# Three transposes write their PSUM banks in order, and the copies out of PSUM reorder instead

## What was changed

Before, the transposes of `xn_turn` and `u_turn` write their PSUM bank with a stride of four elements, and the copies read and write in order. In `g_turn` each column goes to one of four runs of 32, a walk through PSUM with a stride of 32 elements. The change lets all three write in order. ScalarE's copies `xnT_out` and `u_out` and VectorE's subtraction `u_low` now write SBUF with a stride of four elements (16 bytes); `u_low` also reads its SBUF operand with that stride. `gT` becomes a plain row of 512 tokens, its copy has plain runs of 128, and `out_proj` loads its stationary matrix from `gT` with a stride of four elements. The number of instructions and their waits stay as they are.

```diff
-            gT = own("gT", [P, 2, NT, SEQ // NT])
+            gT = own("gT", [P, 2, SEQ])
...
-                eng.activation(xnT[:, par, :], bank(4), ACT.Copy).then_inc(S1["xnT"], 1)
+                eng.activation(xnT[:, par, :].rearrange("d (p r) -> d r p", r=NT),
+                               bank(4).rearrange("d (r p) -> d r p", r=NT), ACT.Copy).then_inc(S1["xnT"], 1)
...
-                eng.activation(uT[:, 0, PAD:], bank(7), ACT.Copy).then_inc(M["uT"], 1)
+                eng.activation(uT[:, 0, PAD:].rearrange("d (p r) -> d r p", r=NT),
+                               bank(7).rearrange("d (r p) -> d r p", r=NT), ACT.Copy).then_inc(M["uT"], 1)
...
-                w = P // NT
-                eng.activation(gT[:, :, :, c * w:(c + 1) * w],
-                               bank(5)[:, 0:2 * P].rearrange("e (j r p) -> e j r p", j=2, r=NT), ACT.Copy).then_inc(M["gT"], 1)
+                eng.activation(gT[:, :, c * P:(c + 1) * P], bank(5)[:, 0:2 * P].rearrange("e (j t) -> e j t", j=2),
+                               ACT.Copy).then_inc(M["gT"], 1)
...
-                eng.tensor_tensor(uT[:, 1, PAD:], bank(7), uT[:, 0, PAD:].bitcast(F32),
+                eng.tensor_tensor(uT[:, 1, PAD:].rearrange("d (p r) -> d r p", r=NT),
+                                  bank(7).rearrange("d (r p) -> d r p", r=NT),
+                                  uT[:, 0, PAD:].bitcast(F32).rearrange("d (p r) -> d r p", r=NT),
                                   ALU.subtract).then_inc(M["u_lo"], 1)
...
-                    mm = eng.transpose(bank(4)[:, r:SEQ:NT], xn[:, r, :], ident[:, :])
+                    mm = eng.transpose(bank(4)[:, r * P:(r + 1) * P], xn[:, r, :], ident[:, :])
...
-                    mm = eng.transpose(bank(7)[:, r:SEQ:NT], xn[:, r, :], ident[:, :])
+                    mm = eng.transpose(bank(7)[:, r * P:(r + 1) * P], xn[:, r, :], ident[:, :])
...
-                    mm = eng.transpose(bank(5)[:, j * P:(j + 1) * P].rearrange("e (r p) -> e p r", r=NT),
-                                       gn[:, c % 2, j * P:(j + 1) * P], ident[:, :])
+                    mm = eng.transpose(bank(5)[:, j * P:(j + 1) * P], gn[:, c % 2, j * P:(j + 1) * P], ident[:, :])
...
-                        mm = eng.matmul(bank(at)[:, r * D:(r + 1) * D], gT[:, j, r, :], outT[:, j, :], start=(j == 0),
+                        mm = eng.matmul(bank(at)[:, r * D:(r + 1) * D], gT[:, j, r:SEQ:NT], outT[:, j, :], start=(j == 0),
                                         stop=(j == 1))
```

## The program it belongs to

```python
x = x + attention(layernorm(x))   # q k^T softmax v, projection with bias
x = x + moe(layernorm(x))         # rms norm, 16 experts, top 4, swiglu
x = x + mamba2(layernorm(x))      # in-projection, causal conv of width 4, scan, gated norm, out-projection
x = x + moe(layernorm(x))
```

## Where the time went without the edit

| | before |
|---|---|
| median of 3 executions | 859.1 us (858.92 to 862.43) |
| the profiled execution | 858.92 us, span 857.2 us |
| granted TensorE clock, mean | 0.966 |
| busy: PE, DVE, ACT, POOL | 89%, 80%, 64%, 31% of the span |
| chain that ended last | PE 52%, DVE 18%, issue 15%, POOL 7%, ACT 5% |
| attention and preparation | about 0 to 150 us of the span |
| Mamba stage | about 345 to 660 us of the span |

### Profiler output for the unedited kernel

The page is one execution under the profiler, slowest core; times in us unless marked ns, Lnnn a source line. Parts: engine busy times, 40 slices in busy tenths (PEclk is TensorE's granted clock), DMA queues, the critical chain, the costliest instruction groups (busy, mean ns, idle before and its releaser), DMA issues.

```text
span 857.2 us, 14840 instructions
## 1 busy us (share of the span) xinstructions
PE 759.2 (89%) x3896; PEld 605.7 (71%) x3896; DVE 684.1 (80%) x1612; ACT 545.6 (64%) x934; POOL 266.1 (31%) x417
## 2 busy tenths in 40 slices
PE   6869998789999999787888878798787899999997
PEld 4657676668888887566766767676575688888886
DVE  3478888889999998586777878678756978999996
ACT  4455565788888887536545364554624778888885
POOL 2125353600111020144545455454545211011110
PEclk9999999899999999999899999999977999999999
DMA  8000000645554552000000000000003445655552
GB/s 235 2 1 3 5 2 16 219 170 178 189 188 180 190 184 98 1 1 1 0 2 3 2 3 1 3 0 2 2 1 133 163 163 191 210 190 201 190 193 73
DMA packets 29202, 76.95 MB, mean 90 GB/s; under 512 B 4867, under 2 KB 9438, under 8 KB 29150
## 3 DMA queue, kind: packets, MB, share of 16 engines
q1 hardware_dynamic: 28996, 76.36, 26.1%
q10 hardware_dynamic: 154, 0.00, 0.0%
HBM read 73.73 MB, written 2.62 MB: 89 GB/s over the span
## 4 chain that ended last, share of the span: by engine, by line
PE 52%; DVE 18%; issue 15%; POOL 7%; ACT 5%; POOLq 0%; DMA 0%; DVEq 0%; SPq 0%; ACTq 0%
PE ps L1490 7%; PE ps L1491 6%; PE ps L1492 6%; PE ps L1471 6%; PE ps L1472 6%; PE ps L1473 6%; DVE conv_acc L1141 3%; POOL rt_small L399 3%; DVE t L941 2%; DVE gram L1196 2%; DVE s_lo L1069 1%; PE ps L1326 1%; POOL g L510 1%; DVE xn L1088 1%; PE ps L1520 1%
## 5 line engine op out<-in xcount | busy, mean ns | idle before, releaser
L714 ACT ACTIVATE s_ring<-ps,b1T 128x512 f32<-128x512 f32 x256 | 172.7, 689 | 71.3 <-PE ps L1492 70.1
L1103 DVE SCALAR_TENSOR_TENSOR s_ring<-s_ring,top_col,r_all 128x1024 f32<-128x1024 f32 x128 | 174.8, 1366 | 38.3 <-ACT s_ring L714 36.8
L1069 DVE TENSOR_TENSOR s_lo<-s_ring,s_hi 128x1024 fp32r<-128x1024 f32 x128 | 164.2, 1283 | 0.0
L702 ACT ACTIVATE s_hi<-s_ring 128x1024 fp32r<-128x1024 f32 x128 | 134.4, 1050 | 2.9 <-DVE s_ring L1103 2.9
L1490 PE MATMUL ps<-ffn_hi,w_hi 128*128 (+1 forms) x256 | 105.2, 411 | 1.0 <-issue 1.0
L1471 PE MATMUL ps<-s_hi,w_hi 128*128 128x512 f32 x256 | 102.1, 399 | 1.4 <-DVE s_lo L1069 1.4
L1491 PE MATMUL ps<-ffn_lo,w_hi 128*128 (+1 forms) x256 | 102.5, 400 | 0.0
L1492 PE MATMUL ps<-ffn_hi,w_lo 128*128 (+1 forms) x256 | 102.5, 400 | 0.0
L1472 PE MATMUL ps<-s_lo,w_hi 128*128 128x512 f32 x256 | 101.8, 398 | 0.0
L1473 PE MATMUL ps<-s_hi,w_lo 128*128 128x512 f32 x256 | 101.6, 397 | 0.0
L451 POOL CAST rows_r<-rows_f 80x512 fp32r<-80x512 f32 x16 | 13.3, 830 | 260.8 <-DMA rows_f<-route_dram 260.8
(11 more groups left out here) (238 smaller groups left out, 1626.6 us busy)
## 6 DMA issues: line engine op xcount, KB each, us to landing
r_all<-route_dram SPq DMA_DIRECT2D x128, 512.0 KB, 3.9
out_dram<-X SPq DMA_DIRECT2D x8, 256.0 KB, 4.4
X<-in_L_attn_a_x_dram SPq DMA_DIRECT2D x1, 1792.0 KB, 9.0
rows_f<-route_dram SPq DMA_DIRECT2D x48, 32.0 KB, 2.5
w_rows<-in_L_ffn_mlp_w_dram SPq DMA_DIRECT2D x1, 1024.0 KB, 12.1
route_dram<-route_cols SPq DMA_DIRECT2D x64, 8.0 KB, 1.4
in_rows<-in_L_attn_b_W_in_dram SPq DMA_DIRECT2D x1, 384.0 KB
X<-in_L_attn_a_x_dram SPq DMA_DIRECT2D x1, 256.0 KB, 2.7
```

The lines of the kernel that those rows point to most:

```text
L702: eng.activation(s_hi[:, q % NR, :, :], s_ring[:, q % NR, :, :], ACT.Copy).then_inc(F["hi"], 1)
L714: eng.activation(s_ring[:, q % NR, e % 2, :], bank(e % 4), ACT.Silu, bias=b1T[:, e:e + 1], scale=ALPHA).then_inc(F["act"], 1)
L1069: eng.tensor_tensor(s_lo[:, q % NR, :, :], s_ring[:, q % NR, :, :], s_hi[:, q % NR, :, :].bitcast(F32), ALU.subtract).then_inc(F["lo"], 1)
L1103: eng.scalar_tensor_tensor(out=s_ring[:, q % NR, :, :], in0=s_ring[:, q % NR, :, :], scalar=top_col[:, 0:1], in1=r_all[:, q % NR, :, :], o ...
```

## On the chip

Change in run time: +1.4%.

| | before | after |
|---|---|---|
| median | 859.01 us (857.51 to 862.43, 4 executions) | 870.44 us (869.9 to 875.33, 4 executions) |
| the profiled execution | 858.92 us, span 857.2 us | 871.93 us, span 870.2 us |
| granted TensorE clock, mean | 0.966 | 0.966 |
| busy PE, DVE, ACT | 759.2, 684.1, 545.6 us | 770.9, 688.4, 553.1 us |

The ratio of after to before is 1.014, with a 95% interval of 1.0093 to 1.0187. The change costs 11.4 us. A ratio leaves out executions more than 1.5% above the fastest of their kernel, and a median does not.

The account below looks back on a forecast made before the run. The prediction took VectorE's own list of work to set the pace in the Mamba step. Transposes at -0.5 us and copies at +0.5 us came to near nothing, giving 859.3 us, range 855 to 867 us.

Parts of the forecast that it names:

- about 1.1 us of slack: In a Mamba step, the out-projection ends at 513.72 us, 1.1 us before VectorE's addition to X.
- the weight load of the out-projection: In a Mamba step, the out-projection's strided weight loads were taken to have 1.1 us of slack.
- at their old speed: ScalarE and VectorE walk SBUF at 16 bytes without slowing: the copy stays 0.60 us, the subtraction 0.68 us.
- the strongest way to the slower side: Out-projection: strided loads take twice as long, 3.9 instead of 1.95 us a step, about 7 us; with slower copies about 868 us.
- everything slower by more than 0.5%: Whole kernel: the outcome of a time more than 0.5% slower, given a chance of 21%.
- a second term: Copies into SBUF: likely +0.5 us; only VectorE's subtraction is close to the chain, 1.4 us if it grew by a quarter.
- 0.05 us to each group of four: Mamba and attention transposes: writing PSUM in order saves this per group, 1.6 us at most, likely -0.5 us.

## Review

### Why the prediction was wrong

The forecast was 859.3 us, no change, with 867 us as the upper end. The kernel took 870.44 us, ratio 1.014 (1.0093 to 1.0187).

**The main cause: the out-projection's weight load.** The change loads a stationary matrix of 128 x 128 float32 from SBUF at a stride of 16 bytes. One such load took 329 ns in the median instead of 192, and the 16 products of a Mamba step 3.89 us instead of 1.95. With only that load, the plain gT and its in-order transposes put into the kernel before, the time was 870.12 us (ratio 1.0124). With the whole change kept but that load in order again, it was 861.65 us (ratio 1.0044). Both together show it. In steps of the Mamba stage at a granted clock of 1.00 the strided load added 1.1 to 1.4 us, of about 1.5 to 1.8 us that the whole change added.

**How it reaches the end.** The forecast read about 1.1 us of slack between the end of the out-projection and VectorE's addition to X, and that was right: 1.94 us more of work left VectorE idle for 1.00 us in the trace of the kernel after, where it had not waited before. Over the eight additions the waits rose from 4.4 to 12.1 us, 7.7 us more. The Mamba stage grew by 10.0 us. The rest of that is about the size of what VectorE's slower subtraction adds (below).

**The step that failed.** The forecast put the weight load of the out-projection at no cost, hidden in its slack, because it took as the likely case that engines walk SBUF at a stride of 16 bytes "at their old speed", with no row that showed one operation of that kind. The case that came true was named as the strongest way to the slower side, with a load of twice the length, 3.9 us, about 7 us in sum and 868 us in all. Its price was nearly right: with the strided load alone the kernel took 867.79 us in an execution with a mean granted clock of 0.962, where the kernel before took 860.04 to 861.71 us, about 7 us less. Its weight was wrong: everything slower by more than 0.5% got 21%, and the range ended below 868 us.

**The copies.** This is a second term that was too small. The forecast took ScalarE's copy as unchanged, allowed VectorE's subtraction to grow by a quarter (1.4 us in sum) and entered +0.5 us for both. The copy grew from 597 to 1099 ns and the subtraction from 683 to 1072 ns. The copy had 2.5 us of slack before the subtraction begins. The subtraction had none: its 0.39 us in each of eight steps make 3.1 us (an estimate), and where the granted clock was 1.00 a step grew by 0.36 to 0.42 us whenever these two operations were slow. With the whole change kept and only the load in order, the ratio stood at 1.0044 (1.0004 to 1.0084), and at equal clock 3 to 4 us stayed (861.39 and 861.89 us at a mean clock of 0.967, against 857.11 and 858.68 us). With the copy and subtraction of uT and its transposes changed alone the kernel took 860.12 us, ratio 0.9993 (0.996 to 1.0027), which looks like nothing, but its clock was higher (median 0.970 against 0.962). At equal clock it took more: 860.34 us at 0.967 against 856.9 and 859.28. With the attention's copy changed alone it took 860.65 us, ratio 0.9982 (0.9927 to 1.0036), at nearly the clock of the kernel before (median 0.964), so that copy cost nothing that could be measured. The strided load's 7 us and these 3 to 4 us make up the 11.4 us.

**The transposes.** The forecast gave 0.05 us to each group of four, from 0.65 us for strided writes against 0.60 us for the router's transposes. After the change the in-order transposes took 0.66 us, and in the first Mamba step of the kernel before the strided ones took 0.60 us, so that difference was not due to the layout. The term is nil. The Trainium skill, in "Advanced Engine Details and Errata", section "Memory Cachelines", says that a non-contiguous pattern in PSUM slows matmuls significantly. The traces do not agree for these writes of float32: a transpose took 273 ns in the median at a stride of four elements, at a stride of 32 and in order.

**Why the stride costs.** At a stride of 8 bytes the load took 196 ns, the subtraction 684 and the copy 638; at 16 bytes 329, 1072 and 1099. The Trainium skill, in the same section "Memory Cachelines", says that SBUF has lines of 16 bytes and that at least two accesses have to fall in a line to hide the memory's latency. The runs agree: two float32 in 16 bytes are almost free and one is not. That a line of 16 bytes is the reason is not shown by two strides alone; a stride of 12 bytes was not run. The Trainium skill, in "SBUF — State Buffer", section "Door 1: The DMA port swizzle", puts the free stride for float32 at 4. If that means a step of four elements, as here, the measurement differs and decides.

### What to carry to other kernels

Where a layout has to be reordered between TensorE and SBUF, the side of PSUM was the free place in this kernel: transposes wrote there at strides of 4 and 32 float32, and ScalarE's copy read there at a stride of 4, all at full speed. A stride of 16 bytes in SBUF made weight loads 1.7, copies 1.85 and subtractions 1.6 times as long, while 8 bytes cost next to nothing. What such a stride costs depends on the slack behind it. The 16 loads of a step grew by 1.94 us ahead of a wait that had about 1 us of slack, and a step grew by 1.1 to 1.4 us. One subtraction without slack grew by 0.39 us, and a step grew by as much. Where small costs are to be separated by whole times, the granted clock has to be compared too: with the slow copy and subtraction alone it hid about 3 us.

### What the runs showed of the hardware that was not expected

The strided weight load did not follow TensorE's clock. Stretches of the out-projection in the kernel after (us from the start; length; busy PE, PEld for TensorE's weight loads, DVE, ACT, POOL; granted clock; DMA):

```profile
448.50:452.30 3.80, 3.80 (x19) 3.80 (x18) 2.96 (x12) 1.10 (x1) 0.00 (x0) 1.00 0.01 4
...
523.40:527.20 3.80, 3.80 (x19) 3.80 (x18) 2.85 (x12) 1.11 (x1) 0.00 (x0) 0.55 0.00 0
```

At a granted clock of 1.00 (2.4 GHz) and at 0.55 (mostly the lower level, 1.2 GHz) the 16 products took 3.89 us alike. In the kernel before they did follow it:

```profile
511.80:513.70 1.90, 1.90 (x20) 1.90 (x19) 1.74 (x9) 0.60 (x1) 0.00 (x0) 1.00 0.00 0
621.50:624.70 3.20, 3.20 (x18) 3.20 (x19) 2.49 (x10) 0.00 (x0) 0.00 (x0) 0.61 0.02 5
```

There 1.95 us at the full clock became 3.25 us at 0.61. So the strided load is bounded by something other than the engine's clock. That this is the rate at which SBUF gives the elements is likely and not shown.

With the Mamba part at a stride of 8 bytes the ratio to the kernel before was 0.9943 (0.9903 to 0.9983), though none of the operations was shorter. With all transposes in order and nothing reordered it was 0.9951 (0.9874 to 1.0028). The executions that enter these two ratios are those with the higher clocks, 0.966 to 0.982 and 0.962 to 0.985. At equal clock the times are near those of the kernel before: at a stride of 8 bytes 856.65 us at 0.967 and 860.31 us at 0.966, against 857.11 and 858.68, 858.87 and 862.03 us. So a gain is not shown.
